# A second side bank for one input product, B and C as rows of the delta-rank product, and W_in not centred

**Trace summary.** How to read it: one execution, slowest core, us unless ns; L and a number is a source line. 1 busy time by engine, 2 the same in 40 slices (tenths; PEclk the granted TensorE clock), 3 DMA queues, 4 the chain that set the end, 5 groups by cost and what they waited for, 6 DMA issues and landing times.

```text
span 3087.2 us, 51879 instructions
## 1 busy us (share of the span) xinstructions
PE 2890.9 (94%) x17232; PEld 2308.7 (75%) x17232; DVE 2598.2 (84%) x3652; ACT 2025.1 (66%) x3298; POOL 1893.3 (61%) x2050
## 2 busy tenths in 40 slices
PE   8899999999999899999999789999999999999997
PEld 5677777777777777777777678888888888888886
DVE  6999999999999999999999977777777777777765
ACT  5887888888788788878888544444444444444443
POOL 2778787777878777787877444444444444444444
PEclk9999999999999999999999999999999999999999
DMA  1323432432343243334324230000000000000000
GB/s 46 69 56 76 89 69 62 90 68 64 76 90 67 64 90 62 69 76 85 68 61 100 62 98 15 21 21 21 21 21 21 21 21 21 21 21 21 15 14 21
DMA packets 67156, 160.35 MB, mean 52 GB/s; under 512 B 4113, under 2 KB 53521, under 8 KB 54225
## 3 DMA queue, kind: packets, MB, share of 16 engines
q0 software_dynamic: 13680, 99.62, 16.3%
q1 hardware_dynamic: 53216, 57.41, 5.7%
HBM read 40.62 MB, written 16.78 MB: 19 GB/s over the span
## 4 chain that ended last, share of the span: by engine, by line
PE 65%; DVE 17%; issue 10%; ACT 5%; POOL 1%; DVEq 0%; DMA 0%; ACTq 0%; POOLq 0%
PE bx_ps L1766 19%; PE side L807 11%; PE ht_ps L812 9%; PE bx_ps L812 8%; DVE h L714 6%; PE ht_ps L1766 5%; PE side L1770 5%; DVE y_acc L700 5%; PE bx_ps L1770 4%; PE side L895 2%; ACT da L531 2%; ACT tap L450 1%; DVE f_rw L1605 1%; DVE f_a_parts L1724 1%; DVE f_a L1718 1%
## 5 line engine op out<-in xcount | busy, mean ns | idle before, releaser
L714 DVE TENSOR_TENSOR_SCAN h<-da,bx_ps 128x512 f32<-128x512 f32 x1024 | 1220.4, 1209 | 87.8 <-PE bx_ps L812 44.0
L382 POOL TENSOR_SCALAR v<-u_t,bc 128x512 f32<-128x512 f32 x1024 | 715.0, 792 | 154.3 <-PE bx_ps L812 101.9
L1376 POOL TENSOR_TENSOR f_aw<-f_a,f_rw_all 128x512 f32<-128x512 f32 x256 | 336.3, 1314 | 670.3 <-DVE f_a L1718 389.0
L812 PE MATMUL ht_ps<-ident,h 128*128 128x128 f32 x4096 | 630.4, 277 | 93.8 <-DVE y_acc L700 69.2
L531 ACT ACTIVATE da<-delta,a_neg 128x512 f32<-128x512 f32 x1024 | 700.6, 720 | 5.2 <-DVE h L714 5.1
L812 PEld LDWEIGHTS bx_ps<-ident,v 128*128 128x128 f32 x4096 | 488.8, 142 | 246.7 <-issue 157.2
L812 PE MATMUL bx_ps<-ident,v 128*128 128x128 f32 x4096 | 626.0, 276 | 18.9 <-POOL v L382 18.7
L812 PEld LDWEIGHTS ht_ps<-ident,h 128*128 128x128 f32 x4096 | 465.7, 142 | 146.0 <-DVE h L714 92.7
L1724 DVE TENSOR_TENSOR f_a_parts<-f_a,f_a_parts 128x512 fp32r<-128x512 f32 x256 | 246.1, 962 | 221.1 <-ACT f_a_parts L1494 221.0
L700 DVE SCALAR_TENSOR_TENSOR y_acc<-ht_ps,bc,y_acc 128x512 f32<-128x512 f32 x512 | 372.5, 728 | 1.6 <-PE ht_ps L812 1.5
L549 ACT ACTIVATE part<-ht_ps,bc 128x512 f32<-128x512 f32 x384 | 262.8, 684 | 123.6 <-PE ht_ps L812 118.9
(11 more groups left out here) (222 smaller groups left out, 4727.3 us busy)
## 6 DMA issues: line engine op xcount, KB each, us to landing
part_sum<-part POOLq DMA_DIRECT2D x95, 1024.0 KB, 7.0
xs<-in_x SPq DMA_DIRECT2D x16, 512.0 KB, 8.4
xr<-in_x SPq DMA_DIRECT2D x16, 512.0 KB, 4.0
x_between<-xr SPq DMA_DIRECT2D x16, 512.0 KB, 2.9
f_xg<-x_between SPq DMA_DIRECT2D x16, 512.0 KB, 3.9
f_xr<-x_between SPq DMA_DIRECT2D x16, 512.0 KB, 4.9
out<-f_o SPq DMA_DIRECT2D x16, 512.0 KB, 2.9
w_in<-in_w_in SPq DMA_DIRECT2D x1, 1024.0 KB, 6.2
```

The lines of the kernel that those rows point to most:

```text
L382: nc.gpsimd.tensor_scalar(v[:, n % 2, j], u_t[:, par, j], bc[:, par, j, n:n + 1], 1.0, ALU.mult, ALU.mult).then_inc(v_ready, 1)
L714: nc.vector.tensor_tensor_scan(h[:, n % 2, i], da[:, n % 2, i], bx_ps[i][:, :], 0.0, ALU.mult, ALU.add).then_inc(scan_done, 1)
L812: last = nc.tensor.transpose(out[:, i * P:(i + 1) * P], b, ident[:, :])
L1376: nc.gpsimd.tensor_tensor(aw[:, k], a[:, k], rw_all[par][:, k], ALU.mult).then_inc(aw_step, 1)
```

**Starting point.**

- median of 3 runs: 3082.77 us (3081.71 to 3086.36)
- profiled execution, its own time: 3089.21 us
- span of its trace: 3087.2 us
- PE busy, whole span: 2890.9 us (94%)
- VectorE (DVE) busy: 2598.2 us (84%)
- ScalarE (ACT) busy: 2025.1 us (66%)
- GpSimd (POOL) busy: 1893.3 us (61%)
- granted TensorE clock, mean: 0.991
- chain that ended last: PE 65%, DVE 17%, issue 10%, ACT 5%

**Computes.**

```python
x = x + layernorm(mamba(layernorm(x)))          # then the same around the expert layer

def mamba(x):                                    # d_inner 512, d_state 16, dt_rank 64
    xc, z = split(x @ W_in.T)
    xc = silu(causal_conv(xc, conv_w, k=4) + conv_b)
    dBC = xc @ W_x.T                             # 64 columns for delta, 16 B, 16 C
    delta = softplus(dBC[..., :64] @ W_dt.T + b_dt)
    Bm, Cm = dBC[..., 64:80], dBC[..., 80:96]
    deltaA = exp(delta[..., None] * A)
    BX = delta[..., None] * Bm[:, :, None, :] * xc[..., None]
    hs = associative_scan(a2 * x1 + x2)          # along the 512 tokens
    y = einsum('bldn,bln->bld', hs, Cm) + Dp * xc
    return y * silu(z) @ W_out.T
```

**Modification.**

- Of the four input products of a sequence that give x, the one of c = 1 now goes to the second bank of `side`, and products 1 and 2 wait for one release less.
- B and C become rows 64 to 95 of the product that gives the delta rank. One ScalarE copy takes all 96 rows out, and four flips of 32 x 128 bring B and C into the layout that was computed before with 16 products of 32 columns.
- W_in is not centred; the norm on GpSimd subtracts the mean in the same instruction in which it scales.
- In the prologue the copy of the delta rank comes ahead of the second sequence's norm on ScalarE, and the flips of u and the z products are put in another order.

```diff
     xc, zs = xc_zs[:, :, 0], xc_zs[:, :, 1]
-    dt_raw = sb("dt_raw", [DTR, T])
+    dt_raw = sb("dt_raw", [DTR + 2 * NS, T])
     bc = sb("bc", [P, 2, TT, 2 * NS])
...
     work_b = sb("work_b", [P, DC, T])
-    means = y_acc[:, 0, 0:P]
     wo_stats = y_acc[:, 1, 0:6 * DC].rearrange("p (c k) -> p c k", c=DC)
...
     loaded = sem("loaded")
-    means_ready = sem("means_ready")
-    w_in_mean = sem("w_in_mean")
-    w_in_centred = sem("w_in_centred")
     wo_step = sem("wo_step")
...
     pool_passed = sem("pool_passed")
+    pe_passed = sem("pe_passed")
     st_done = sem("st_done")
...
     DT = (36, 39, 42, 45)
-    BC_IN = (37, 39, 40, 42)
+    BC_IN = 38
     U_FLIP = (45, 48, 51, 54)
...
         return y_done, YS * m + on_dve(n, i) + 1
+
+    def x_bank(c):
+
+        return c % 2 if c < 2 else 0
...
                 pool.wait_ge(rstd_done, s + 1)
-                nc.gpsimd.tensor_scalar(xs[:, j], xs[:, j], rstd[:, j:j + 1], 1.0,
-                                        ALU.mult, ALU.mult).then_inc(xn_done, 1)
+                nc.gpsimd.tensor_scalar(xs[:, j], xs[:, j], mv[:, j, 0:1], rstd[:, j:j + 1],
+                                        ALU.subtract, ALU.mult).then_inc(xn_done, 1)
...
         nc.gpsimd.memset(one[:, :], 1.0).then_inc(ident_ready, 1)
-        nc.gpsimd.memset(means[:, :], 1.0 / DM).then_inc(means_ready, 1)
         pool.wait_ge(ident_ready, 3)
...
                     for k in range(TAPS - 1):
-                        nc.scalar.activation(tap[:, c % 2, k], side[:, 0], ACT.Copy, scale=conv_w[:, c, k:k + 1])\
+                        nc.scalar.activation(tap[:, c % 2, k], side[:, x_bank(c)], ACT.Copy, scale=conv_w[:, c, k:k + 1])\
                             .then_inc(tap_step, 1)
-                    nc.scalar.activation(xc[:, par, c], side[:, 0], ACT.Identity, bias=conv_b[:, c:c + 1],
+                    nc.scalar.activation(xc[:, par, c], side[:, x_bank(c)], ACT.Identity, bias=conv_b[:, c:c + 1],
                                          scale=conv_w[:, c, TAPS - 1:TAPS]).then_inc(tap_ready, 1)
...
                     act.wait_ge(dt_done, DC * s)
+                    act.wait_ge(bc_done, s)
                 act.wait_ge(dtr_done, s + 1)
-                nc.scalar.activation(dt_raw[:, :], side[0:DTR, 0], ACT.Copy).then_inc(dt_raw_ready, 1)
+                nc.scalar.activation(dt_raw[:, :], side[0:DTR + 2 * NS, 0], ACT.Copy).then_inc(dt_raw_ready, 1)
             if q == BC_COPY:
...
         nc.scalar.preload_act_table_set("natural_log_exp_and_others")
+        act.wait_ge(dtr_done, 1)
+        nc.scalar.activation(dt_raw[:, :], side[0:DTR + 2 * NS, 0], ACT.Copy).then_inc(dt_raw_ready, 1)
         norm(1, RSTD)
-        act.wait_ge(dtr_done, 1)
-        nc.scalar.activation(dt_raw[:, :], side[0:DTR, 0], ACT.Copy).then_inc(dt_raw_ready, 1)
         first_softplus(0)
...
         first_z(3)
-        for half in range(2):
-            dve.wait_ge(w_in_mean, half + 1)
-            for e in range(MC):
-                cols = slice(half * DI, (half + 1) * DI)
-                nc.vector.tensor_tensor(w_in[:, e, cols], w_in[:, e, cols], ht_ps[half], ALU.subtract).then_inc(w_in_centred, 1)
         dve.wait_ge(bc_ready, 1)
...
+        def flip_bc():
+            pass_waits(pe, pe_passed)
+            for j in range(TT):
+                last = nc.tensor.transpose(side[:, 1, j * 2 * NS:(j + 1) * 2 * NS],
+                                           dt_raw[DTR:DTR + 2 * NS, j * P:(j + 1) * P],
+                                           ident[DTR:DTR + 2 * NS, DTR:DTR + 2 * NS])
+            last.then_inc(bc_done, 1)
+
         def prep(s, par, q):
...
                         pe.wait_ge(z_raw_ready, DC * s)
-                    pe.wait_ge(tap_ready, DC * s + c)
-                    if isinstance(s, int) and s == 1:
-                        pe.wait_ge(w_in_centred, 2 * MC)
+                    pe.wait_ge(tap_ready, DC * s + max(0, c - 1 if c < DC - 1 else c))
                 if e in range(MC):
-                    last = mm(side[:, 0], w_in[:, e, c * P:(c + 1) * P], xn_t[:, e], e == 0, e == MC - 1)
+                    last = mm(side[:, x_bank(c)], w_in[:, e, c * P:(c + 1) * P], xn_t[:, e], e == 0, e == MC - 1)
                     if e == MC - 1:
...
                 pe.wait_ge(xc_ready, DC + s)
-                last = mm(side[0:DTR, 0], w_x[:, c, 0:DTR], xc[:, par, c], c == 0, c == DC - 1)
+                last = mm(side[0:DTR + 2 * NS, 0], w_x[:, c], xc[:, par, c], c == 0, c == DC - 1)
                 if c == DC - 1:
                     last.then_inc(dtr_done, 1)
-            if q in BC_IN:
-                j = BC_IN.index(q)
+            if q == BC_IN:
                 if begun(2 * (s - 1)):
                     pe.wait_ge(o_ready, 2 * (s - 1))
-                elif j == 0:
+                else:
                     pe.wait_ge(xn_t_ready, MC * (s + 1))
-                for c in range(DC):
-                    last = mm(side[:, 1, j * 2 * NS:(j + 1) * 2 * NS], xc[:, par, c, j * P:(j + 1) * P],
-                              w_x[:, c, DTR:DTR + 2 * NS], c == 0, c == DC - 1)
-                if j == TT - 1:
-                    last.then_inc(bc_done, 1)
+                pe.wait_ge(dt_raw_ready, s + 1)
+                flip_bc()
             if q in DT:
...
                     pe.wait_ge(relu_ready, DC * s + c)
-                mm(side[:, 0], w_dt[:, c * P:(c + 1) * P], dt_raw[:, :], True, True).then_inc(dt_done, 1)
+                mm(side[:, 0], w_dt[:, c * P:(c + 1) * P], dt_raw[0:DTR, :], True, True).then_inc(dt_done, 1)
             if q in U_FLIP:
...
                     pe.wait_ge(w_out_centred, DC)
+                if not (isinstance(s, int) and s >= SEQS - 2):
+                    pe.wait_ge(tap_ready, DC * (s + 2) + 2)
                 if j >= 2 and s < SEQS - 1:
...
             else:
-                pe.wait_ge(w_in_centred, 2 * MC)
+                pe.wait_ge(z_raw_ready, DC)
             flip(ht_ps[i % 2], [h[:, n % 2, c, i * P:(i + 1) * P] for c in range(DC)]).then_inc(ht_done, 1)
...
-        def first_bc(j):
-            for c in range(DC):
-                last = mm(side[:, 1, j * 2 * NS:(j + 1) * 2 * NS], xc[:, 0, c, j * P:(j + 1) * P],
-                          w_x[:, c, DTR:DTR + 2 * NS], c == 0, c == DC - 1)
-            if j == TT - 1:
-                last.then_inc(bc_done, 1)
-
         def first_z(c):
...
                 pe.wait_ge(xc_ready, c + 1)
-                last = mm(side[0:DTR, 0], w_x[:, c, 0:DTR], xc[:, 0, c], c == 0, c == DC - 1)
+                last = mm(side[0:DTR + 2 * NS, 0], w_x[:, c], xc[:, 0, c], c == 0, c == DC - 1)
                 if c < DC - 1:
...
             last.then_inc(dtr_done, 1)
-            first_bc(0)
+            keep_warm(ht_ps[1], 8)
             pe.wait_ge(dt_raw_ready, 1)
             for c in range(DC):
-                mm(bx_ps[c][:, :], w_dt[:, c * P:(c + 1) * P], dt_raw[:, :], True, True).then_inc(dt_done, 1)
-            for j in range(1, TT):
-                first_bc(j)
+                mm(bx_ps[c][:, :], w_dt[:, c * P:(c + 1) * P], dt_raw[0:DTR, :], True, True).then_inc(dt_done, 1)
+            flip_bc()
             first_u(0)
             first_z(0)
+            first_u(1)
             first_z(1)
-            first_u(1)
+            first_u(2)
             first_z(2)
             keep_warm(bx_ps[0], 8)
-            first_u(2)
+            first_u(3)
             first_z(3)
-            keep_warm(bx_ps[0], 8)
-            first_u(3)
-            pe.wait_ge(z_raw_ready, DC)
-            pe.wait_ge(means_ready, 1)
-            for half in range(2):
-                for e in range(MC):
-                    last = mm(ht_ps[half], means[:, :], w_in[:, e, half * DI:(half + 1) * DI], e == 0, e == MC - 1)
-                last.then_inc(w_in_mean, 1)
```

**After the run.** Run time went down by 0.96%.

The changed kernel took 3055.39 us (median of 4 runs, 3054.96 to 3058.17) against 3083.74 us before (4 runs): a ratio of 0.9904, 95% interval 0.989 to 0.9918, about 29 us. The profiled execution took 3058.17 us, its span is 3056.1 us against 3087.2, with a granted clock of 0.993 against 0.991.

A forecast was written before the change was run, and what follows sets the result against it. VectorE, nearly full in the scan stage, was taken as the bound, with gains only where it waits for TensorE. 3082.8 - 36 (scan stage) - 7 (prologue) = 3040 us, between 3015 and 3062.

The forecast's parts named there:

- TensorE's relief: Scan stage: four flips replace the 32 B and C matmul instructions per sequence, 3.9 us; PE loses about 3.3 us per sequence.
- the product with 96 rows: Scan stage: the wider delta product has the same moving columns, so it was given the same time.
- How much of it reaches the end: Scan stage: half of 4.6 us, 2.4 us per sequence, reaches the end as VectorE fills up; 36 us over 15 prepared sequences.
- The second bank: Scan stage: two of three waits of the input product go; they cost PE 2.0 us per sequence, 1.3 counted.
- VectorE as the ceiling: Scan stage: VectorE, 102.57 of 109 us, cannot shrink; at most about 6.4 us per sequence, only where it waits for TensorE.
- The norm with two vector operands: Normalising on GpSimd with two vector operands was counted as free.
- The prologue: Before the first scan: 5.33 us of B/C products and W_in's centring go, dt_raw is copied earlier; together 7 us.
- the steady one: Scan stage: the term of 2.4 us per sequence over 15 prepared sequences, 36 us.
- the centring of W_in: Prologue: it goes; its last subtraction ends as the first scan starts at 56.33 us; part of the 7 us.
- the way to the other side: GpSimd norm or later side-bank release delays v or decays by over 3 us per sequence; 3090 us; slower 0.05.

**Why the prediction was right, and where its steps were off.**

The prediction was 3040 us, faster, within 3015 to 3062; the kernel took 3055.39 us. The direction and the range held, the middle was 15 us too low. The gain is mostly that of the B/C products in the scan stage, 17 of about 29 us; it is smaller than forecast since ScalarE became the limit of the stretch once TensorE was relieved. Below, a period is the time of one sequence in the scan stage, read from one store of its result to the next; an ordinary period is the value around which most of 13 in a row lie.

**What made the kernel faster.** The largest part is that B and C come out of the delta product and four flips. With that part alone undone the kernel took 3074.5 us, a ratio of 0.9958 to the kernel before where the full change has 0.9904: 0.54%, 17 us. Undoing the second bank alone gave 0.992, 0.16% or 5 us, within the reach of the intervals, and with both undone, so that the prologue and the norm were left, the kernel was 0.25% or 8 us faster than before. The three make 30 us against 29 measured.

**TensorE's relief.** The prediction put it at 3.3 us per sequence for B and C. TensorE's busy time fell from 98.92 to 95.70 us in a period of the scan stage, 3.2 us, and the product with 96 rows took 592 ns against 618 with 64. The Trainium skill, "TensorE: Matmul & The Clock Gate", section "Step-by-step: what each phase is for", says that the throughput of a matmul goes by its moving columns, one per cycle. Those stayed at 512, and the trace agrees that the added rows cost nothing. It does not agree on the rate: 96 of these fp32 products took 49.0 us of TensorE, 0.51 us apiece, and at the granted 2.4 GHz that is about 2.4 cycles for a column.

**How much of it reaches the end.** This is the term that was too large: half of 4.6 us of TensorE per sequence was forecast to reach the end, written as 2.4 us (half is 2.3) and 36 us over fifteen sequences. Over 13 periods it was 108.21 - 106.73 = 1.5 us, a third of the 4.6: 19 us in all, and the two stretches behind them gave nothing more. Two things took the rest.

First, the bound moved. Before, TensorE was full for the 16 us around the B/C products (16.00 of 16) and ScalarE waited for it there, 0.49 and 1.03 us. With the narrow products put back into the changed kernel these waits came back, 0.50 and 1.03 us, and the ordinary period was 107.6 us for 106.2. With those products gone ScalarE became the limit: its silu over x waits 1.56 us, since GpSimd is still adding the conv taps, and from there it runs 26 us without a wait. A saving of 1.3 us on ScalarE (the gate's silu over a quarter of its columns) shortened the changed kernel's ordinary period by 1.3 us, from 106.2 to 104.9, and that of the kernel before by only 0.2 to 0.3 us, from 108.0 to 107.8. A cut of two conv adds on GpSimd also brought 104.9 us. With 1.1 us less of VectorE the ordinary period stayed at 106.2 us. Half of the output projection left out, 3.5 us of TensorE per sequence, brought nothing either, though seven of that kernel's 13 periods were long ones, as described below. The change made an ordinary period 1.8 us shorter.

The second bank meets the same limit. The prediction counted 1.3 us per sequence for it; undone, it cost 5 us in all, 0.3 us per sequence. The waits of the input products for ScalarE did go, 23.8 us in 12 sequences. But ScalarE then waited for GpSimd's conv ahead of the silu, 1.6 us instead of 0.6.

Second, some periods are long. Two of the 13 took 108.6 us against 106.2. In both, a transfer that adds ScalarE's parts to the sum part_sum took 9.1 and 8.5 us where ordinary ones take about 7, and GpSimd issued the next one more than 2 us later. In the first, v (u scaled by a column of B) then came 1.85 us late for TensorE; the second was late by 0.9 us already at its start, behind a last transfer of 8.8 us in the period before. The mean after lies 0.5 us above the ordinary period and the mean before 0.2 us above its own, so long periods took 0.3 us per sequence, 4 us in the 13.

**VectorE as the ceiling.** The prediction argued from VectorE being nearly full (102.6 of 109 us). That gave a usable upper bound for the gain, but not the cause: with the norms' statistics taken over half the features, VectorE only waited longer at the next scan (1.12 us for 0.58), and the period stayed. The Trainium skill, "Perfetto Trace Analysis", section "Identifying the Most-Contended Engine", tells to find the bottleneck engine by occupancy, for VectorE, ScalarE and GpSimd by its percentage. Over a whole period that points at VectorE (101.8 of 106.2 us) and not at ScalarE (90.0), and here the experiments decide against it; over 18 us of the stretch behind the silu ScalarE has 17.7 and is the one.

**The norm with two vector operands.** The prediction counted it as free. Two of them in a row take 2.43 us against 0.95 before, 2.9 us more of GpSimd per sequence. With one vector operand ordinary periods stayed at 106.2 us, so there it is free. The two long periods took 107.3 and 107.4 us instead of 108.6, but the next one 108.8 instead of 107.2, and the kernel took 3054.7 us, which the intervals do not tell from 3055.4. So free holds for the whole time, though the instruction is far from free on GpSimd. The Trainium skill, "Perfetto Trace Analysis", section "GPSIMD Engine Instruction", warns that a GpSimd span is unreliable and that start-to-start spacing is to be used; by that spacing, in the long period from 554.01 to 556.43 us, it is 1.21 us apiece, and by the same group's median 1.22, so here the two agree.

**The prologue.** 7 us were forecast, and the first scan starts 11.2 us earlier (45.12 for 56.33). That the term was too small and the steady one too large is why the sum came within 15 us: in the two traces the first scan gave 11 us and all the rest 20, against 7 and 36. Two of its steps were off. The B/C products were taken at the 5.33 us that their row shows, but the granted clock was 0.50 there, TensorE's level of 1.2 GHz, from 29.8 to 43.2 us; eight of the same products just before, at 1.00, took 1.08 us, which makes 3.2 us for the 24. In the changed kernel the clock stayed at 1.00, and the eight delta products took 3.70 us instead of 5.77. With 2.1 us for those, 2.1 for the B/C products, 1.5 for eight z products (5.30 us for 3.76) and 0.4 for a flip of u (1.09 for 0.65), I estimate that up to 6 of the 11.2 us go with the clock. Ahead of the fall, from 26 to 28 us, TensorE had been busy 1.21 of 2 us, and it waited 0.93 us for the copy of the delta rank. The changed prologue puts eight flips there whose result nobody reads, and was busy 2.00 of 2. Both traces with the old prologue show 0.50 for over 13 us; of nine with the new one two show it, for about 3 us, and their first scan still starts at 45.60 us, against 44.57 to 45.55 in the others. No run took those flips out alone, so it is not shown that they hold the clock.

The prediction also put the centring of W_in on the way to the first scan, and there it cost little. Its products ran while GpSimd made the first v, and TensorE's next flip waited for v. VectorE's last subtraction then held the scan: 1.05 us from the start of that flip to the scan, against 0.80 after, so about 0.3 us. The last flip of u already comes 10.95 us earlier (40.10 for 51.05). With the prologue and the norm alone the execution was 5 to 11 us faster than before (a ratio of 0.9965 to 0.9985).

**What was named as the way to the other side**, a dearer norm or the later release of the bank costing over 3 us per sequence, did not come. GpSimd behind schedule and v late were seen in a long period, 2.4 us over an ordinary one, but what started that was a late transfer and not the norm.

**Open.** Why a transfer of part_sum lands after 7 us in most cases and after 9 in some was not looked into, nor why more of them did in the kernel with half of the output projection. Whether GpSimd's conv was worth anything in the kernel before was not tried.

**What to carry to other kernels.**

The busiest engine of a period is the upper bound of a gain, not its cause: look at the stretch in which the change acts for the engine that runs without a wait, and for the one that takes over when it is relieved. Where two kernels differ in what bounds them, give both the same small relief on the engine in question; here 1.3 us of ScalarE was worth 0.2 to 0.3 us before the change and 1.3 us after it. Compare single periods and not only means, since a few long ones can hide part of a gain, here 0.3 of 1.8 us. Read the granted clock beside every row that a term is taken from: a price from a stretch at 0.50 is not the price at 1.00.

**What the runs showed of the hardware.**

- On GpSimd a tensor_scalar over 128x256 with two vector operands (subtract, then multiply) took 1216 ns in the median, with one vector operand and an immediate 489 ns. I had not expected a difference.
- In the prologue of the kernel before, eight fp32 products with 32 moving columns took 1.08 us at a granted clock of 1.00, and 24 of them 5.33 us at 0.50: 0.135 against 0.222 us apiece.
- Four fp32 flips of 32x128 took 0.43 us together, 0.11 us apiece, against 0.15 us for one of 128x128 in the scan stage.
- The accumulating transfer of 1 MB issued by GpSimd landed after 6.9 to 9.1 us in the same kernel.
